# The last chunk's output store cut into four transfers, the last-computed rows by themselves

## What was changed

SyncE's loop stores chunks 0 to 4 as before. The sixth chunk's store becomes four: rows 0 to 2 of each tile for channel half 0 when half 0's addition of product 4 is done, the same for half 1, and then the fourth row of each tile for half 0 and for half 1, each when its addition of product 5 is done. For one half, rows 0 to 2 of the four tiles are runs of 3 x 96 f32 (1152 bytes), four on each of 128 partitions, and the fourth rows are runs of 96 f32 (384 bytes), four on each partition. A channel's whole chunk is one run of 6144 bytes. Nothing is changed on another engine.

```diff
-            with sp.Fori(0, CCH) as i:
+            with sp.Fori(0, CCH - 1) as i:
                 sp.wait_ge(s_y, YS * i + YS)
                 sp.dma_start(out.rearrange("(a p) n -> p a n", p=P)[:, :, bass.ds(i * CW, CW)],
                              value[:, :, bass.ds(i * CW, CW)]).then_inc(s_stored, 16)
-            sp.wait_ge(s_stored, 16 * CCH)
+
+            def last_rows(m, lo, hi):
+                def of(t):
+                    return t[:, (CCH - 1) * CW:].rearrange("p (t n) -> p t n", t=TR)[:, :, lo * W:hi * W]
+                sp.dma_start(of(out[m * P:(m + 1) * P]), of(value[:, m])).then_inc(s_stored, 16)
+
+            for m in range(HALVES):
+                sp.wait_ge(s_y, YS * CCH - 3 + m)
+                last_rows(m, 0, WT - 1)
+            for m in range(HALVES):
+                sp.wait_ge(s_y, YS * CCH - 1 + m)
+                last_rows(m, WT - 1, WT)
+            sp.wait_ge(s_stored, 16 * (CCH - 1 + 2 * HALVES))
```

## The computation

```python
def _L1_conv_ref(x, weight_matrix):
    ...
    w = weight_matrix.reshape(c_in, kh, kw, c_out).transpose(3, 0, 1, 2)
    out = jax.lax.conv_general_dilated(x, w, window_strides=(1, 1), padding=[(1, 1), (1, 1)],
                                       dimension_numbers=('NCHW', 'OIHW', 'NCHW'))
    return out
...
x = x + _L0_conv_ref(_gn(x), L0_conv_Wq, L0_conv_bq, L0_conv_Wk, L0_conv_bk, L0_conv_Wv, L0_conv_bv)
x = x + _L1_conv_ref(_gn(x), L1_conv_weight_matrix)
```

## Where the time went without the edit

| what | time |
|---|---|
| median of 3 runs | 483.86 us |
| the profiled execution, timed | 483.96 us |
| its span in the profile | 482.2 us |
| mean granted TensorE clock | 0.973 |
| PE busy | 428.0 us (89%) |
| DVE busy | 374.4 us (78%) |
| ACT busy | 218.7 us (45%) |

### One profiled run, no edit

The page is one execution under the profiler, slowest core; times in us unless marked ns, Lnnn a source line. Parts: engine busy times, 40 slices in busy tenths (PEclk is TensorE's granted clock), DMA queues, the critical chain, the costliest instruction groups (busy, mean ns, idle before and its releaser), DMA issues.

```text
span 482.2 us, 6477 instructions
## 1 busy us (share of the span) xinstructions
PE 428.0 (89%) x2222; PEld 366.1 (76%) x2222; DVE 374.4 (78%) x615; ACT 218.7 (45%) x304; POOL 115.1 (24%) x148
## 2 busy tenths in 40 slices
PE   0399996997999999993199999999999999999994
PEld 0254444664787777772099999999999999999994
DVE  5879996762579999997899967885894895886750
ACT  1546767864788888883135214214312411511200
POOL 1216100003469998898400000000000000000000
PEclk9999998999999999998589999999999999999999
DMA  8950300124248888887000030020002003003003
GB/s 337 413 239 1 73 1 0 34 67 132 65 75 170 160 167 169 146 165 149 1 1 0 1 130 2 2 106 24 0 16 114 0 0 130 0 0 130 0 0 130
DMA packets 14439, 40.44 MB, mean 84 GB/s; under 512 B 1363, under 2 KB 8150, under 8 KB 14294
## 3 DMA queue, kind: packets, MB, share of 16 engines
q0 software_dynamic: 8400, 15.34, 16.9%
q1 hardware_dynamic: 6022, 24.89, 13.3%
HBM read 30.79 MB, written 9.44 MB: 83 GB/s over the span
## 4 chain that ended last, share of the span: by engine, by line
PE 67%; DVE 9%; ACT 8%; DMA 6%; POOL 4%; issue 3%; SPq 1%; DVEq 1%; POOLq 0%; ACTq 0%
PE psum L897 47%; PE psum L760 10%; DMA xn<-x 3%; PE psum L738 2%; DVE scratch L1060 2%; DMA table_ring<-inverse 2%; ACT scratch L583 2%; PE psum L870 2%; PE psum L745 2%; ACT scratch L577 2%; PE psum L724 2%; ACT psum L574 2%; DMA value<-x 1%; DVE stats L1094 1%; DVE value L1086 1%
## 5 line engine op out<-in xcount | busy, mean ns | idle before, releaser
L897 PE MATMUL psum<-v_ring,u_w 128*128 128x384 f32 x1260 | 226.5, 342 | 0.0
L897 PEld LDWEIGHTS psum<-v_ring,u_w 128*128 128x128 f32 x1260 | 226.3, 188 | 0.0
L673 ACT ACTIVATE v_ring<-v_buf 128x768 fp32r<-128x768 f32 x35 | 29.6, 846 | 102.4 <-PE psum L897 94.6
L824 PE MATMUL psum<-wq_sb,scratch 128*128 128x256 f32 x288 | 72.8, 383 | 1.3 <-ACT scratch L583 1.3
L824 PEld LDWEIGHTS psum<-wq_sb,scratch 128*128 128x128 f32 x288 | 49.4, 190 | 13.8 <-ACT scratch L583 1.3
L760 PE MATMUL psum<-xn,scratch 128*128 128x512 f32 x104 | 48.1, 623 | 2.1 <-DVE scratch L947 2.1
L1172 DVE TENSOR_TENSOR v_ring<-v_buf,v_ring 128x768 fp32r<-128x768 f32 x35 | 33.4, 953 | 21.2 <-ACT v_ring L673 21.2
L760 PEld LDWEIGHTS psum<-xn,scratch 128*128 128x128 f32 x104 | 20.6, 200 | 27.7 <-issue 25.1
L980 DVE TENSOR_REDUCE ext<-scratch 128x1 f32<-128x1536 f32 x24 | 40.1, 1742 | 0.0
L680 ACT ACTIVATE odd_b<-psum 128x384 f32<-128x384 f32 x24 | 11.8, 491 | 58.7 <-PE psum L897 58.7
L1060 DVE TENSOR_TENSOR scratch<-scratch,psum 128x768 f32<-128x768 f32 x24 | 22.8, 951 | 18.4 <-ACT scratch L577 13.8
(11 more groups left out here) (124 smaller groups left out, 581.5 us busy)
## 6 DMA issues: line engine op xcount, KB each, us to landing
xn<-x SPq DMA_DIRECT2D x12, 768.0 KB, 11.8
out<-value SPq DMA_DIRECT2D x6, 1536.0 KB, 5.2
value<-x POOLq DMA_DIRECT2D x21, 384.0 KB, 5.6
table_ring<-inverse POOLq DMA_DIRECT2D x24, 288.0 KB, 5.4
region_w<-wconv SPq DMA_DIRECT2D x6, 384.0 KB, 3.2
region_w<-forward SPq DMA_DIRECT2D x1, 1728.0 KB, 19.7
scratch<-x SPq DMA_DIRECT2D x3, 384.0 KB, 4.7
scratch<-wvT SPq DMA_DIRECT2D x1, 256.0 KB, 11.2
```

The costliest lines, as they stand in the source:

```text
L673: act.activation(split_part(p, 0), transformed(p), ACT.Copy).then_inc(s_hi, 1)
L824: pe.matmul(query_ps[:, d], fq[:, j, a, d * P:(d + 1) * P], wq_sb[:, a, :], start=a == 0, stop=False)
L897: last = pe.matmul(product(p, m).rearrange("p t w -> p (t w)"), u_w[:, n, p, wl, m * P:(m + 1) * P], v_ring[:, p % VS, vl, :, n // 3, n % ...
```

## On the chip

Change in run time: -0.71%.

Over ten runs of each kernel on the same chip the changed kernel took 480.11 us (479.2 to 484.86) and the kernel before 484.19 us (482.51 to 486.63). The ratio of the times is 0.9929 with a 95% interval of 0.9905 to 0.9952, so the change saves 3.4 us (2.3 to 4.6): 0.0071 of 484.19. The two medians alone are 4.1 us apart, inside that interval.

What follows compares the result with a forecast made beforehand. The last store's landing after the last addition was taken to set the end: 5.2 us less 3.0 (1.6 for runs, 1.4 for start and completion) saves about 2.2, 483.9 to 481.7 us; range 480.7 to 483.0 in 8 of 10 cases.

Steps and rivals of the forecast that it cites:

- The direction: Whole kernel: faster by over 0.3% at 0.80, within 0.3% at 0.15, slower by over 0.3% at 0.05.
- the mechanism: Last chunk's store: seven eighths of its bytes leave the end, so the final landing falls from 5.2 to 3.0 us.
- the place of the gain: End of the kernel, after the last addition: the last store's 5.2 us from issue to landing set the end.
- the early pieces would be out of the way: SyncE's queue before 476.58 us: 1152 KB need under 3 of over 6 us, 192 KB get 3 us; queue then empty.
- The 1.4 us for start and completion: Last store's landing: 5.2 us less some 3.8 us of movement leaves about 1.4 us, kept for the small last piece.
- The 50 ns for a run of 384 bytes: Last 192 KB piece: 32 runs for each DMA engine at an estimated 50 ns, 1.6 us, so landing in 3.0 us.
- a term that the forecast put at nothing: Between last addition (476.40 us) and last issue (476.58): no saving counted; the gain was only 5.2 less 3.0.
- a load of 384 KB that landed in 3.2 us: Profile row cited for the last piece's price: taken to show that small transfers pay more than their bytes.
- The strongest way to a slower kernel: Last piece: 150 ns or more a run, 4.8 us, landing 6.2 us, kernel about 485.5 us; slower by over 0.3%: 0.05.
- The forecast took an issue as 0.38 us: SyncE's extra store issues: some 0.38 us each, lying in time when SyncE waits.

## Review

### Why the change saved more than was forecast

The direction, the mechanism and the place of the gain were forecast right; the size was not. Forecast were 481.7 us, a saving of 2.2, in a range of 480.7 to 483.0. Measured were 480.11 us against 484.19, by the ratio of the runs 3.4 us saved (2.3 to 4.6). The median lies 0.6 us under the range. Counted as a saving, the range went from 0.9 to 3.2 us, so the middle of the measured saving lies a little beyond it, and its interval reaches into it.

**The main cause.** Before the change nothing was stored of the last chunk until its last addition, and the program ended 5.80 us later, of which 5.2 us was the landing of a 1536 KB store. After it only 192 KB are left at that point, and the program ends 2.56 us after the addition. With the same four transfers held back until the last addition it took 6.43 us again, and the kernel 484.33 us, no faster than before. So it is what moves ahead of the last addition that brings the gain, and not the smaller transfers.

**What is left sets the tail, step by step.** The tail is the time from the end of the last addition to the end of the span. Each row is one profile of another last chunk:

| left for the end | tail us |
|---|---|
| all 1536 KB, four transfers | 6.43 |
| all 1536 KB, one transfer | 5.80 |
| 768 KB (one half, all rows) | 3.66 |
| 384 KB in 384-byte runs (the fourth row of each tile, both halves) | 3.26 |
| 192 KB in 384-byte runs (the change) | 2.56 |
| 192 KB in 1536-byte runs | 2.31 |

**That the early pieces would be out of the way: right.** It was said that rows 0 to 2 have over 6 us to move, and the fourth rows of half 0 another 3 us. In the window from 474 to 475 us the DMA share was 0.00, and the last piece was issued at 474.96 to an empty queue. The convolution's matmuls took 226.34 us before and after, so nothing shows that these stores slowed it.

**The 1.4 us for start and completion: right.** It was read off the large store as 5.2 us of landing less 3.8 us of movement. The small store landed in 2.1 us with 0.70 us of movement, which leaves the same 1.4.

**The 50 ns for a run of 384 bytes: wrong, and this is the term that was off.** The forecast took 32 runs for each DMA engine at 50 ns, 1.6 us. Measured were 0.70 us, 22 ns a run. That is 0.9 us of the 1.0 us between the forecast saving of 2.2 and the 3.24 us that the two traces show. The rest is a term that the forecast put at nothing: the last issue began 0.18 us after the addition before, and 0.02 us after it now, a difference of 0.16 us. The loop's store has two small instructions of SyncE ahead of it (46 and 29 ns, about half of that) and the one written out has none; the other half is not accounted for. A store written out of the loop does not help by itself: the kernel with all four held back had this too and took 484.33 us. The price had leaned on a load of 384 KB that landed in 3.2 us, taken as a sign that small transfers pay much more than their bytes. But a store of 768 KB landed in 3.3 us, in the kernel with the cut by halves alone: a load from HBM was no guide to the landing of a store of this kernel. Windows of the trace before show it for one of these loads, issued at 88.51 us:

```profile
89.30:91.80 2.50, 2.50 (x28) 1.93 (x26) 1.67 (x4) 2.08 (x3) 0.00 (x0) 1.00 0.57 164
```

It had the DMA engines busy for 2.50 x 0.57 = 1.4 us, where at the large store's 410 GB/s its bytes take under 1 us, and of a landing of 3.2 us about 1.8 were start and completion. Why this load was slower was not tried.

The nearer row was the large store itself, whose 6144-byte runs took 3.8 us / 16 = 0.24 us each: by its rate 384 bytes take 15 ns, and 22 were measured. The strongest way to a slower kernel was 150 ns a run, 4.8 us for each piece, and 485.5 us; it needed seven times the measured price. By its own terms it also comes to more: two such pieces in a row behind an issue at about 473.3 us end at 473.3 + 1.4 + 9.6 = 484.3, where the large store by the same count ended at 481.8, which makes about 486.4 us.

The Trainium skill, page "DMA: Bandwidth & Descriptors", section "Why small descriptors are slow (HBM only)", has about 3 cycles of overhead for each packet on top of one beat for each 32 bytes, and the section "Where 436 GB/s comes from" a clock of 850 MHz. An estimate from that page is (384 / 32 + 3) / 0.85 = 18 ns a run. The measured 22 ns is near it.

The section "Specifications" of the same page of the Trainium skill gives at least 512 bytes for line rate, and a read-modify-write by the DMA engine below that. The trace agrees that the short runs are slower, but the difference is small: 0.70 us for 192 KB in runs of 384 bytes, 0.55 us in runs of 1536. Whether it comes from a read-modify-write no run here shows.

**Where the profiles show more than 3.24 us.** The profiled spans are 482.2 and 477.5 us, 4.7 apart. Of this 1.47 us comes before the convolution, which begins its matmuls at 249.48 us in one and 248.01 in the other, and the change touches nothing there. Ten runs of the changed kernel spread from 479.2 to 484.86 us, at a mean granted clock of 0.979 in the shortest and 0.964 in the longest, so 1.47 us is within what one execution differs from another. The 1.47 us go with the granted clock of TensorE. In three of the six traces (the kernel before, all four transfers held back, the cut by halves) that clock was 0.66 from 80 to 85 us, so that part of the stretch ran at the lower of its two levels (1.2 and 2.4 GHz), and the matmuls of the convolution began at 249.05 to 249.52 us. In the other three, the change among them, it was 1.00, and they began at 247.86 to 248.01. The kernel before and the change had one trace each, so the profiled pair alone flatters the change by 1.5 us. Like compared with like, the four executions at the highest mean clock are 482.25 to 482.63 us before (at 0.977, of 19) and 479.20 to 479.48 us after (at 0.979, of 10): 3.1 us apart, near the 3.24 of the tails. Why the clock falls there in one execution and not in another was not tried.

### What to carry to other kernels

When a kernel ends with a store, write down which part of the output gets its last term when, and store everything that is complete while the last term is still computed; only the piece that needs the last instruction should be left. Price that piece as a fixed part read from a store of the same kind and direction (landing less movement, 1.4 us here), and the movement from the DMA share of narrow windows, not from a load of the same size. Cutting a store without issuing any of it earlier is worth nothing (6.43 us against 5.80), and once 192 KB are left the fixed part is two thirds of the landing, so a still finer cut has at most 0.7 us to win here. Before the spans of two traces are compared, compare the granted clock window by window ahead of the change.

### What the runs showed of the hardware that was not expected

- A 384-byte run to HBM cost a DMA engine 22 ns, and 192 KB in such runs took 0.70 us against 0.55 us in 1536-byte runs. Short runs were expected to cost over twice as much.
- An issue took longer when others stood right ahead of it. The view of the store's line gives min, median and max ns of one issue, first after the change, where the four are spread over 7 us, then with all four held back to the end:

```profile
L384 SPq DMA_DIRECT2D out<-value x4: 380/388/397, 467.9 to 475.0; - x4
```

```profile
L384 SPq DMA_DIRECT2D out<-value x4: 396/780/1298, 476.0 to 478.1; - x4
```

The forecast took an issue as 0.38 us. That holds for one that stands alone; of four in a row one took 1.30 us. It cost nothing there, as the DMA engines' share was 1.05 to 1.12 from 477 to 481 us.
